# LayerNorm statistics one tile ahead, with the squares on ScalarE instead of GpSimd

**Profile.** One profiled execution on the slowest core, in us unless ns is written; L12 is line 12 of the kernel. 1 busy time (PEld: TensorE's weight loads), 2 busy tenths in 40 slices (PEclk: granted clock), 3 DMA queues, 4 the chain that ended last, 5 costly groups with the idle time before them and its releaser, 6 DMA issues.

```text
span 7418.6 us, 82482 instructions; the slowest of 8 cores (7363.1 to 7418.6 us)
## 1 busy us (share of the span) xinstructions
PE 4868.5 (66%) x29568; PEld 2477.5 (33%) x29568; DVE 2024.9 (27%) x4211; ACT 2063.0 (28%) x3299; POOL 476.1 (6%) x628
## 2 busy tenths in 40 slices
PE   2555545588888997888889444667763456677546
PEld 1222222233333773333367211334431123344222
DVE  3544455311111221111122233321112332111233
ACT  1232323211111001111100011567760136777300
POOL 1222222100000010000000000000000000000000
PEclk9666776788888998888899677789986778899778
DMA  3222222200000111000011400000003000000355
GB/s 98 82 76 76 71 71 80 80 23 26 24 25 22 48 58 51 26 26 23 27 35 54 133 23 12 8 7 4 5 18 99 23 1 1 1 1 1 90 151 150
DMA packets 147691, 339.45 MB, mean 46 GB/s; under 512 B 18400, under 2 KB 57568, under 8 KB 137568
## 3 DMA queue, kind: packets, MB, share of 16 engines
q1 hardware_dynamic: 105600, 216.58, 9.4%
q10 hardware_dynamic: 20448, 54.60, 2.8%
q0 software_dynamic: 21248, 63.00, 2.3%
HBM read 271.13 MB, written 62.98 MB: 45 GB/s over the span
## 4 chain that ended last, share of the span: by engine, by line
PE 50%; DVE 16%; ACT 13%; issue 9%; DMA 9%; POOL 2%; DVEq 1%; SPq 1%; ACTq 0%; POOLq 0%
PE P L260 44%; ACT ptb L240 9%; PE P L254 6%; DMA out<-ost 2%; DMA wqf<-wq 2%; DMA wof<-wo 2%; DMA ff_scr<-dst 2%; DVE wgbx L240 1%; POOL sqst L240 1%; DVE P L240 1%; DVE wubx L240 1%; DVE s1c L240 1%; DVE attb L240 1%; ACT fgo L240 1%; DVE tn L240 1%
## 5 line engine op out<-in xcount | busy, mean ns | idle before, releaser
L240 ACT ACTIVATE ptb<-P,ccol 128x1024 bf16<-128x1024 f32 (+3 forms) x1664 | 1294.5, 819 | 559.6 <-PE P L254 355.8
L260 PE MATMUL P<-xnf,wgbx 128*128 128x512 bf16 x2816 | 811.2, 453 | 363.0 <-DVE wubx L240 363.0
L260 PE MATMUL P<-vh,ptb 128*128 128x129 bf16 x7424 | 659.5, 226 | 440.4 <-ACT ptb L240 427.2
L260 PEld LDWEIGHTS P<-vh,ptb 128*128 128x128 bf16 x7424 | 465.6, 100 | 963.8 <-issue 962.1
L260 PE MATMUL P<-wdbx,guT 128*128 128x257 bf16 x5344 | 669.9, 283 | 67.8 <-DVE dst L240 62.4
L260 PE MATMUL P<-xnf,wubx 128*128 128x512 bf16 x2816 | 638.3, 380 | 0.0
L240 DVE TENSOR_TENSOR P<-P,masks_s 128x128 f32<-128x128 f32 x1024 | 255.0, 295 | 1369.9 <-PE P L254 1368.4
L260 PEld LDWEIGHTS P<-wdbx,guT 128*128 128x128 bf16 x5344 | 534.8, 101 | 170.2 <-issue 90.7
L260 PEld LDWEIGHTS P<-xnf,wgbx 128*128 128x128 bf16 x2816 | 303.6, 112 | 830.3 <-issue 638.9
L240 DVE TENSOR_TENSOR guT<-fgo,fgo 128x512 bf16<-128x512 f32 x176 | 121.9, 693 | 1584.5 <-ACT fgo L240 1584.5
L260 PE MATMUL P<-ident_bf,xnb 128*128 128x128 bf16 x768 | 119.1, 300 | 635.7 <-DVE xnb L240 609.3
(11 more groups left out here) (124 smaller groups left out, 4201.2 us busy)
## 6 DMA issues: line engine op xcount, KB each, us to landing
xb<-x_full SPq DMA_DIRECT2D x64, 1024.0 KB, 5.6
wg<-wg SPq DMA_DIRECT2D x88, 256.0 KB, 2.7
wu<-wu SPq DMA_DIRECT2D x88, 256.0 KB, 3.0
wd<-wd SPq DMA_DIRECT2D x176, 128.0 KB, 2.1
ff_scr<-dst POOLq DMA_DIRECT2D x128, 128.0 KB, 2.1
xnq<-xo_scr SPq DMA_DIRECT2D x8, 2048.0 KB, 7.7
wqf<-wq SPq DMA_DIRECT2D x32, 512.0 KB, 4.8
xo<-x_own ACTq DMA_DIRECT2D x64, 256.0 KB, 4.2
```

The lines of the kernel that those rows point to most:

```text
L240: getattr(e, m)(*aa, **kk).then_inc(s.h, 1))
L260: e.matmul(out=o, lhsT=l, rhs=r, start=st, stop=sp, skip_group_check=sk))
```

**Old kernel.**

| What | us |
|---|---|
| timed runs | 7398.18 and 7721.48 (median 7559.83) |
| profiled execution, its own time | 7420.13 |
| its span (slowest of 8 cores, 7363.1 to 7418.6) | 7418.6 |
| busy: TensorE, VectorE, ScalarE, GpSimd | 4868.5, 2024.9, 2063.0, 476.1 |
| GpSimd's squares `sqst<-xb` in all (256 of 1052 ns) | 263.1 |
| TensorE idle before the transposes of `xnb`, in all | 635.7, of it 609.3 released by VectorE's `xnb` |

**Reference program.**

```python
xn = _layernorm(x, axis=-1)
x = x + _L0_attn_ref(xn, Wq, bq, Wk, bk, Wv, bv, Wo, bo) + _L0_ffn_ref(xn, wq_gate, ..., s_down)

def _layernorm(x, axis=-1, eps=1e-5):
    m = jnp.mean(x, axis=axis, keepdims=True)
    v = jnp.var(x, axis=axis, keepdims=True)
    return (x - m) / jnp.sqrt(v + eps)
```

**Change tried.** The statistics of tile j move into `plan_stats(j)`, which is called one tile ahead: first for tile 0, then for tile j+1 before tile j is normalised. The squares move from GpSimd's multiply to ScalarE's Square. VectorE's wait for the transposes that last read the `xnb` slot is dropped, and GpSimd's compute semaphore goes.

```diff
-        for jj in range(4):
-            j = 4 * r + jj
+        def plan_stats(j):
             ib = j % 2
             wait("sync", sV, xb_free[ib])
-            wait("sync", sG, xb_free_g[ib])
+            wait("sync", sS, xb_free_s[ib])
             ldx = dma("sync", qX[ib], xb[ib][:], x_in[j * 128:(j + 1) * 128, :])
             wait("vector", qX[ib], ldx)
             runi("vector", "reduce_sum", out=s1c[ib][:], in_=xb[ib][:], axis=AX.X)
-            wait("vector", sPE, xnb_free[ib])
-            wait("gpsimd", qX[ib], ldx)
+            wait("scalar", qX[ib], ldx)
             cells = [s2c[ib], tcell[ib], s3c[ib], s4c[ib]]
             red4 = 0
             for q4 in range(4):
                 half = (q4 % 2) * 512
-                wait("gpsimd", sV, sq_red[q4 % 2])
-                sq4 = runi("gpsimd", "tensor_tensor", out=sqst[:, half:half + 512],
-                           in0=xb[ib][:, q4 * 512:(q4 + 1) * 512],
-                           in1=xb[ib][:, q4 * 512:(q4 + 1) * 512], op=ALU.mult)
-                wait("vector", sG, sq4)
+                wait("scalar", sV, sq_red[q4 % 2])
+                sq4 = runi("scalar", "activation", out=sqst[:, half:half + 512],
+                           in_=xb[ib][:, q4 * 512:(q4 + 1) * 512], func=AF.Square)
+                wait("vector", sS, sq4)
                 red4 = runi("vector", "reduce_sum", out=cells[q4][:],
                             in_=sqst[:, half:half + 512], axis=AX.X)
                 sq_red[q4 % 2] = red4
...
             wait("scalar", sS, rr0)
-            rr = runi("scalar", "activation", out=rcell[ib][:], in_=rcell[ib][:],
-                      func=AF.Exp, scale=-0.5)
+            return runi("scalar", "activation", out=rcell[ib][:], in_=rcell[ib][:],
+                        func=AF.Exp, scale=-0.5)
+
+        if r == 0:
+            rr_pend = plan_stats(0)
+        for jj in range(4):
+            j = 4 * r + jj
+            ib = j % 2
+            rr = rr_pend
+            if j + 1 < 4 * NCH:
+                rr_pend = plan_stats(j + 1)
             wait("vector", sS, rr)
             ap = runi("vector", "tensor_scalar", out=xnb[ib][:], in0=xb[ib][:],
```

More of the change, by code:

```diff
@@ L208, in mks @@
         return s
-    sPE, sV, sS, sG = mks("sPE"), mks("sV"), mks("sS"), mks("sG")
+    sPE, sV, sS = mks("sPE"), mks("sV"), mks("sS")
     qC, qWKV, qSD, qXN, qKV, qKVg, qXQ, qP4a, qP4b, sDBG = (
@@ L227, in build_program @@
     sOUT = [mks(f"sOUT{i}") for i in range(2)]
-    E2S = {"vector": sV, "scalar": sS, "tensor": sPE, "gpsimd": sG}
+    E2S = {"vector": sV, "scalar": sS, "tensor": sPE}
     def wait(eng, sem, val):
@@ L315, in build_program @@
     xb_free = [0, 0]
-    xb_free_g = [0, 0]
+    xb_free_s = [0, 0]
     sq_red = [0, 0]
@@ L357, in build_program @@
                 sq_red[q4 % 2] = red4
-            xb_free_g[ib] = sq4
+            xb_free_s[ib] = sq4
             wait("vector", sV, red4)
```

**Predicted.** VectorE's serial chain per tile was taken to set the pace; 11 us lost inside each chunk less 2.4 to 3 gained between, net 8, times 16, about 130 us on some 7,415, gave 7,545 us, range 7,490 to 7,630.

**After the run.** The edit cost 1.6% of the run time.

The kernel became slower: the ratio of the time after to the time before is 1.016, with a 95% interval of 1.0099 to 1.0222; whether the loss is above 2% the interval leaves open. The median of all timed runs went from 7578.59 to 7625.32 us. In some executions of either kernel the cores of one die show a lower clock and the time is some per cent longer; the ratio leaves those out, and the profiled execution of after is one of them (7600.35 us). Its lines are read from core 0, where TensorE's granted clock from 100 to 1370 us is 0.68 before and 0.65 after; core 5, with 0.71 and 0.70, stands beside it where that clock bears on a number. The runs of before that count have a mean of 7416 us, of which 1.6% is 119 us (73 to 165 us by the interval).

What follows compares the result with a forecast made beforehand.

Steps and rivals of the forecast that it cites:

- Main cause: VectorE inside a chunk: tile j+2 loads into the slot `xnb`(j) just freed, uncovered, so VectorE waits 5.6 us to landing.
- The squares: Rival tested in the experiments: ScalarE's squares, queued in program order with its PSUM copies, became the brake; no chance given.
- 1.35 us for `xnb`: VectorE inside a chunk: the normalisation's 1.35 us in the new tile distance of about 13.3 us.
- 5.6 for the load: Inside a chunk: VectorE waits out the next tile's load, 5.6 us to landing.
- 6.1 from row sum to the next `xnb`: VectorE's chain from row sum to the end of the small combines: about 6.1 us left of 6.84.
- The gain for a chunk's first tile: Between chunks the load has long landed; the chain shrinks from 8.5 to about 6.1 us, gaining 2.4, perhaps 3 us.
- instead of 8: Net loss per chunk, 8 us: 11 us lost inside it, less the gain between chunks.
- about 130 us: Whole changed stage: net loss of 8 us per chunk, times 16 chunks.
- some 7,415: Base time in us to which the prediction added its loss of about 130 us.
- TensorE was said only to wait longer: TensorE, off the path inside a chunk, only waits longer; no cost in the main sum.

**Why the prediction was right about the loss and wrong about the number.**

**Main cause, predicted and shown.** The look-ahead puts the statistics of tile j+2 right behind the normalisation of tile j, and the load of tile j+2 may start only when that normalisation has freed one of the two input slots. VectorE therefore waits out the load: 5.05 to 5.25 us per tile in one chunk of the trace, 221.2 us in all in front of 42 of 56 row sums on core 0 from 100 to 1370 us, three in each chunk, where before it waited for nothing there. With a third input slot and nothing else changed, that wait fell to 0.0, the next stage started 142.9 us earlier than in the kernel after, and the lowest run took 7393.58 us against 7415.52 for the kernel before. The Trainium skill says in "DMA: Bandwidth & Descriptors", section "Rules for kernel authors", to issue a transfer early, compute, and wait on its semaphore late; the trace agrees, for here the wait came right after the issue, and at 5.05 to 5.25 us it held the whole landing time, 4.9 us in the median.

**The squares were not the cause.** With the squares on ScalarE and the statistics in the old order the time stayed where it was (7411.34 us against 7415.52 for the kernel before). With the look-ahead alone and the squares on GpSimd the loss was larger: 7595.68 us, and the next stage started 164.2 us later than in the kernel before.

**The sum.** The prediction built the distance from one tile's normalisation to the next inside a chunk from 1.35 us for `xnb`, 5.6 for the load and 6.1 from row sum to the next `xnb`, with semaphores about 13.3 us; it measured 12.54. For the first of them the chain was 1.35, 5.05 and 5.93 us, 12.33 in all. The oversized term was mainly the load: 5.6 us was its median on the slowest core before, and VectorE waited 221.2 / 42 = 5.27 us for it on average. The 6.1 us was a small slip: two squares at 0.43 us less each, taken from the 6.84 us that the chain had before, leave 5.98. The gain for a chunk's first tile was forecast as 2.4 to 3 us; from a chunk's last normalisation to the next chunk's first it measured 55.79 - 53.34 = 2.45 us on core 0 and 55.30 - 51.93 = 3.37 us on core 5. So a whole chunk lost 90.96 - 84.48 = 6.5 us on core 0 and 89.70 - 83.90 = 5.8 us on core 5 instead of 8. Over 16 chunks that is about 104 and 93 us, and as a mean of all cores the next stage started 95.8 us later, where the prediction had said about 130 us.

**Where the number failed.** The prediction set its loss "on some 7,415" us, which is the level of the profiled execution, and so came to 7,545 us. But the stated time before was 7559.83 us, the median of two timed runs at 7398.18 and 7721.48 us, and 7,545 us lies below it: read against that median, a text that argues for 130 us of loss gives a number for a small gain, and the kernel became 1.6% slower. The step that failed is the base, not the mechanism; the loss should have been added to the time that it would be compared with, or given as a ratio. Against the mean of 7416 us that the ratio starts from, 7,545 us lies close to 7416 x 1.016 = 7535 us, but this is partly luck: in the stage that was changed the loss was 95.8 us and not 130.

**A side effect left out of the sum.** TensorE was said only to wait longer. It did: it idled 9.4 to 9.9 us between one tile's transposes and the next in one chunk of the kernel after (554 to 597 us), where a chunk of before has 6.0 to 7.3 us. On core 0 its granted clock was lower too (stretch, length, busy us of PE, PEld, DVE, ACT, POOL, granted clock, DMA share, GB/s), before and then after.

```profile
100.00:1370.00 1270.00, 687.45 (x3960) 332.00 (x3960) 628.83 (x1027) 380.24 (x900) 331.41 (x378) 0.68 0.22 75
```

```profile
100.00:1370.00 1270.00, 679.48 (x3696) 317.90 (x3696) 524.34 (x942) 485.21 (x1060) 76.82 (x126) 0.65 0.20 70
```

The granted clock, a mean between its levels of 1.2 GHz (0.5) and 2.4 GHz (1.0), is 0.68 before and 0.65 after. From the first key and value matmul of a chunk to the last that adds their bias, core 0 took 36.86 us on average instead of 36.04, some 0.8 us per chunk or 13 us in all. But in the same execution of after, cores 2 to 5 show 0.70 or 0.71 over these 1270 us, with distances inside a chunk as long as on core 0 (12.58 us on core 5), and before they show 0.71 or 0.72. So the longer gaps go with a drop of 0.01 or 0.02 there, and how much of the drop on core 0 belongs to the change stays open.

**What to carry to other kernels.**

Moving work one tile ahead needed one buffer more here: before reordering, list what each load waits for and what now stands between its issue and its first use on the waiting engine. If the step that frees the slot is followed at once by the step that needs the next load, the load is exposed in full, whatever the chain gained elsewhere. A wait that a profile hides behind a longer one (here the squares behind ScalarE's copies, 2.38 us in one tile) shows up only when the longer one is taken away, so a repaired order gains less than the wait it removes.

**What was not expected of the hardware.**

GpSimd's squares slowed VectorE's smallest operations severalfold. An addition of two columns of one element (`s2c<-s2c,tcell`) took 484 ns on average beside GpSimd's squares and 150 ns without them, and the maxima `mk` near the end of a chunk's key/value work 606 against 148 ns. With the look-ahead alone, where GpSimd is idle during the additions but squares the next tile during one of the two maxima, they took 149 and 566 ns: the slowdown follows the time at which GpSimd works, not the instruction. The Trainium skill states in "SBUF — State Buffer", section "SBUF: two separate sides", that the two engines share a port pair as an exclusive lock, taken by VectorE's operations with two SBUF inputs, and that the loser blocks for the whole instruction. The trace agrees, as these lines of the kernel before show (core 0, timeline):

```profile
529.71 2.04 POOL L240 TENSOR_TENSOR sqst<-xb 128x512 f32<-128x512 f32 x2 [0.91 <-DVE s4c L240]
529.76 1.00 DVE L235 TENSOR_TENSOR s2c<-s2c,tcell 128x1 f32<-128x1 f32 x1
...
530.93 0.82 DVE L235 TENSOR_TENSOR s2c<-s2c,s3c 128x1 f32<-128x1 f32 x1
```

Two squares, 2.04 us together, start at 529.71 us. The first addition ends at 530.76, about when the first square is through, and the second at 531.75, when the second is. Over the stage this addition stood up to 1.04 us, as long as one square in the median, and a maximum up to 1.18 us.

One tile's load of 1 MB landed in 4.9 us while all eight cores were in this stage: 1,048,576 bytes in that time are about 214 GB/s for the core.
